# A state-space stage with its loop in another order: later adds and scales, side work ahead of the products, another head

## The chip, the cores and the metric
The kernel runs on one core of one Trainium2 chip. The metric is the device time of one execution in microseconds (us). The five engines (TensorE, VectorE, ScalarE, GpSimd, SyncE) each run their own list of instructions in order and wait for one another on semaphores.

## What is computed
Four residual layers over `x` of 4 x 512 x 128 (float32), each behind a layer norm: attention, a routed FFN (top 1 of 8 experts), a state-space layer, a routed FFN (top 2). The change is in the third layer alone:
```python
xp = x @ W_in;  x_gate, x_in = jnp.split(xp, 2, axis=-1)      # 128 -> 2 x 256
x_in = silu(x_gate) * x_in
x_in = causal depthwise conv over time (4 taps) + conv_b
delta = softplus(x @ W_delta + b_delta);  Bm = x @ W_B;  Cm = x @ W_C   # 256; 16; 16
def step(h, (d_t, b_t, c_t, xt)):                              # h: 256 x 16 states
    h = exp(d_t[..., None] * A) * h + (d_t * xt)[..., None] * b_t[:, None, :]
    return h, einsum('bn,bdn->bd', c_t, h)
y = ys + D * x_in;  return y @ W_out                           # 256 -> 128
```

## The kernel before
`program` runs `attention`, `routed_ffn`, `state_space`, `routed_ffn`; between them all engines meet at a barrier. `state_space` has 4 batches of 512 tokens (`S`), each as 4 tiles of 128 tokens (`TT`), and the 256 inner channels in two halves. Time lies along the columns, so one scan instruction of VectorE does all 512 time steps of one of the 16 states for both halves. The loop has 64 steps (`N_STEPS`): step i is state n = i % 16 of batch b = i // 16. One step is

- GpSimd `inflow` = `dx` * b_n (L1322), up to 4 steps ahead of the scan (`AHEAD`); b_n comes by a DMA that spreads one row of `b_kept` in HBM over all partitions (L1205)
- ScalarE `decay` = exp(`rate` * A_n), for each half, into PSUM, 2 buffers (L1437)
- VectorE: the scan (L1287) into `state`, 3 buffers
- TensorE `outputs_of(i)`: 16 matmul records that make `z` = state times `w_out`, in PSUM, 2 buffers (L1504). It waits until step i - 2 has been taken out of its buffer
- z times c_n is summed in one of two ways. For n in `BY_DVE` VectorE's `add(i)` puts it on `x_sb` (4 instructions, L1276). For n in `BY_ACT` ScalarE's `scale(i)` puts it into `scaled` (4 instructions, L1410), and TensorE's `gather(i)` adds that to the PSUM sum `acc` (L1524). At the batch's end VectorE's `residual` adds `acc` to `x_sb` (L1244).

Before, VectorE's add is one step behind its scan, ScalarE's scale two steps behind its decay, and TensorE takes `outputs_of(i)` first, then `gather(i - 2)` and side work.

Side work prepares the next batch during the loop: the jobs of `PREPARE`, which TensorE does at the steps named in `PE_SIDE` (transposed tokens `xnT`; projections `b`, `c`, `gate`, `delta`, `x`; convolutions `conv` as matmuls with diagonal `taps`, two taps in one step and two in the next). All go through one PSUM bank, `misc`, so each job waits until the one before it has been emptied. The emptying is in the `side` tables: on ScalarE `tokens_turned` (L1342), `b_out` (L1349), `c_out` (L1357), `gate_in` (a copy, L1364), `gates` (silu, L1368), `sizes` (relu and abs, L1375 and L1379), `softs` (exp and ln, L1385 and L1389), `convolved` (L1397); on VectorE `gated` (gate * x, L1230) and `rates` (L1236). GpSimd's `drive` makes `dx` = rate * xc (L1306). The functions exp, silu and ln each load a table on ScalarE (ACT_TABLE_LOAD) when another one was used before.

Ahead of the loop stands the head, which does the same jobs for batch 0, with five PSUM banks in turn.

Of the kernel before, what the change touches and what calls it, by code (L numbers as in the profile page):

```python
# [15 lines left out]
P = 128  # L16
# [1076 lines left out]
def state_space(nc, x_sb, C):  # L1093
# [4 lines left out]
    with ExitStack() as ctx:  # L1098
# [15 lines left out]
        xc = sb("xc", [P, 2, HALVES, S])  # L1114
        size, soft = sb("size", [P, HALVES, S]), sb("soft", [P, HALVES, S])
        rate, dx = sb("rate", [P, 2, HALVES, S]), sb("dx", [P, 2, HALVES, S])
        b_rows = sb("b_rows", [DS, 2, S])
        c_cols = sb("c_cols", [P, 2, TT, DS])
        b_all = sb("b_all", [P, AHEAD, S])
# [23 lines left out]
        mv, rstd, stats_of, std_of, rstd_of = layer_norm_stats(nc, ctx, "m", x_sb)  # L1143
        rstd_all = sem("rstd_all")
        N_STEPS = B * DS
        BY_ACT = (2, 4, 6, 8, 10, 12, 14)
        BY_DVE = tuple(n for n in range(DS) if n not in BY_ACT)
        SKIP_AT = RESIDUAL_AT = 1

        PREPARE = [("xnT", 0), ("b", 0), ("c", 0), ("gate", 0), ("gate", 1), ("delta", 0), ("delta", 1), ("x", 0),
                   ("x", 1), ("conv", 0), ("conv", 1)]
        PE_SIDE = {0: [0], 1: [1, 2], 2: [3], 3: [4], 4: [5], 5: [6], 6: [7], 7: [8], 8: [9], 10: [10]}
        banks = [misc] + [decay[:, k, half, :] for k in range(2) for half in range(HALVES)]
        uses = [(job, half, 0) for job, half in PREPARE]
        for i in range(N_STEPS):
            b, n = divmod(i, DS)
            if b + 1 < B:
# [14 lines left out]

        def bank_number(k):

            return k % len(banks) if k < len(PREPARE) else 0

        def bank(job, half, b):
            return banks[bank_number(use(job, half, b))][:]  # L1180
# [27 lines left out]
        def normalise(eng, b):  # L1208
            if b:
                eng.wait_ge(misc_full, use("xnT", 0, b - 1) + 1)  # L1210
            for t in range(b * TT, (b + 1) * TT):
                last = eng.tensor_scalar(xn[:, t % TT, :], x_sb[:, t, :], mv[:, t, 0:1],
                                         rstd[:, t:t + 1], ALU.subtract, ALU.mult)
            last.then_inc(xn_ready, 1)

        @block.vector
        def _(dve):
            nc.vector.memset(xi[:, :, 0:DC - 1], 0.0).then_inc(consts_ready, 1)
            stats_of(dve, 0, TT)
            rstd_of(dve, 0, TT)  # L1220
            def full(job, half, b):
                dve.wait_ge(misc_full, use(job, half, b) + 1)

            def gated(b, half):

                dve.wait_ge(gate_ready, b + 1)
                full("x", half, b)
                if b:
                    full("conv", half, b - 1)
                nc.vector.tensor_tensor(xi[:, half, DC - 1:], gate[:, half, :], bank("x", half, b),  # L1230
                                        ALU.mult).then_inc(xi_ready, 1)

            def rates(b):
                dve.wait_ge(soft_ready, b + 1)
                dve.wait_ge(ramp_ready, HALVES * (b + 1))
                nc.vector.tensor_tensor(rate[:, b % 2, :, :], rate[:, b % 2, :, :], soft[:], ALU.add  # L1236
                                        ).then_inc(rate_ready, 1)

            def residual(b):

                dve.wait_ge(acc_psum, len(BY_ACT) * (b + 1))
                dve.wait_ge(added, by_dve(DS * b + DS - 1))
                xb = x_sb[:, b * TT:(b + 1) * TT, :]
                nc.vector.tensor_tensor(xb, acc[:].rearrange("p (n d) -> p n d", n=TT), xb,  # L1244
                                        ALU.add).then_inc(x_done, 1)

            normalise(nc.vector, 0)
            stats_of(dve, TT, NT)
            rstd_of(dve, TT, NT)
            dve.sem_inc(rstd_all, 1)  # L1250
            for half in range(HALVES):
                gated(0, half)
            dve.wait_ge(a_exp, 1)
            nc.vector.tensor_scalar(a_neg[:], a_neg[:], -1.0, None, ALU.mult).then_inc(consts_ready, 1)
            for half in range(HALVES):

                nc.vector.tensor_scalar(w_skip[:, half, :], w_out[:, half, :], skip[:, half:half + 1], None,
                                        ALU.mult).then_inc(consts_ready, 1)
            normalise(nc.vector, 1)
            dve.wait_ge(consts_ready, 4)  # L1260
            rates(0)
            dve.wait_ge(xc_ready, HALVES)
            nc.vector.memset(decay[:, :, :, 0:1], 0.0).then_inc(zeros_ready, 1)

            side = {8: [(gated, 0)], 9: [(gated, 1)], 11: [(rates,)]}

            def add(i):

                b, n = divmod(i, DS)
                dve.wait_ge(z_psum, i + 1)  # L1270
                dve.wait_ge(c_ready, b + 1)
                if n:
                    dve.wait_ge(added, by_dve(i) - TT)
                for t in range(TT):
                    xt = x_sb[:, b * TT + t, :]
                    nc.vector.scalar_tensor_tensor(out=xt, in0=z[:, i % 2, t * P:(t + 1) * P],  # L1276
                                                   scalar=c_cols[:, b % 2, t, n:n + 1], in1=xt,
                                                   op0=ALU.mult, op1=ALU.add).then_inc(added, 1)

            for i in range(N_STEPS):  # L1280
                b, n = divmod(i, DS)
                dve.wait_ge(inflow_ready, i + 1)
                dve.wait_ge(decay_ready, i + 1)
                if i >= 3:
                    dve.wait_ge(z_psum, i - 2)

                nc.vector.tensor_tensor_scan(state[:, i % 3, :, :].rearrange("p h t -> p (h t)"),  # L1287
                                             decay[:, i % 2, :, :].rearrange("p h t -> p (h t)"),
                                             inflow[:, i % AHEAD, :, :].rearrange("p h t -> p (h t)"),
                                             0.0, ALU.mult, ALU.add).then_inc(state_ready, 1)  # L1290
                if b + 1 < B:
                    for job, *args in side.get(n, ()):
                        job(b + 1, *args)
                if i and (i - 1) % DS in BY_DVE:
                    add(i - 1)
                if n == RESIDUAL_AT and b:
                    residual(b - 1)
            add(N_STEPS - 1)
            residual(B - 1)

        @block.gpsimd
        def _(pool):
# [7 lines left out]
            for half in range(HALVES):  # L1310
                for k in range(DC):

                    nc.gpsimd.tensor_scalar(taps[:, half, k, :], ident[:], conv_w[:, half, k:k + 1], None,
                                            ALU.mult).then_inc(taps_ready, 1)
            drive(0)
            for i in range(N_STEPS):
                b, n = divmod(i, DS)
                k = i % AHEAD
# [13 lines left out]
        def _(act):  # L1332
# [79 lines left out]

            tokens_turned(0)
            std_of(act, TT, NT)
            b_out(0)
            c_out(0)
            for half in range(HALVES):
                gate_in(0, half)
            gates(0)
            nc.scalar.activation(a_neg[:], a_log[:], ACT.Exp).then_inc(a_exp, 1)  # L1420
            for half in range(HALVES):
                sizes(0, half)
            softs(0)
            for half in range(HALVES):
                convolved(0, half)
            side = {3: [(tokens_turned,)], 4: [(b_out,), (c_out,)], 5: [(gate_in, 0)], 6: [(gate_in, 1), (gates,)],
                    7: [(sizes, 0)], 8: [(sizes, 1)], 10: [(softs,)], 12: [(convolved, 0)], 14: [(convolved, 1)]}
            act.wait_ge(zeros_ready, 1)
            act.wait_ge(consts_ready, 4)
            for i in range(N_STEPS):  # L1430
                b, n = divmod(i, DS)
                if n == 0:
                    act.wait_ge(rate_ready, b + 1)
                if i >= 2:
                    act.wait_ge(state_ready, i - 1)
                for half in range(HALVES):
                    last = nc.scalar.activation(decay[:, i % 2, half, 1:], rate[:, b % 2, half, 1:], ACT.Exp,  # L1437
                                                scale=a_neg[:, half, n:n + 1])
                last.then_inc(decay_ready, 1)
                if b + 1 < B:  # L1440
                    for job, *args in side.get(n, ()):
                        job(b + 1, *args)
                if i >= 2 and (i - 2) % DS in BY_ACT:
                    scale(i - 2)
            scale(N_STEPS - 2)

        @block.tensor
        def _(pe):
# [36 lines left out]
                if end == DC:  # L1485
                    last.then_inc(misc_full, 1)

            for job, half in PREPARE[:-HALVES]:
                project(job, half, 0)
            pe.wait_ge(taps_ready, HALVES * DC)  # L1490
            pe.wait_ge(consts_ready, 1)
# [34 lines left out]

            for i in range(N_STEPS):
                b, n = divmod(i, DS)
                outputs_of(i)
                if i >= 2 and (i - 2) % DS in BY_ACT:  # L1530
                    gather(i - 2)
                if n == SKIP_AT:
                    skipped(b)
                if b + 1 < B:
# [6 lines left out]
                    for j in PE_SIDE.get(n - 1, ()):  # L1541
                        job, half = PREPARE[j]
                        if job == "conv":
                            convolve(half, b + 1, 2, DC)
            gather(N_STEPS - 2)

# [77 lines left out]
```

## Time and profile before
| | us |
|---|---|
| median of 3 runs | 780.29 (779.0 to 783.38) |
| the profiled execution, its own time | 779.98 |
| its span, first to last instruction | 778.2 |
| state-space stage in it | 353 to 609.09 |
| ... first scan of batch 0, 1, 2, 3 starts at | 382.16, 442.41, 500.07, 559.13 |

Over the span TensorE's matmuls are busy 77%, VectorE 65%, ScalarE 49%, GpSimd 46%. These shares are means over four stages with different limits, so the stage has to be read by itself. "Idle before" of a row is the time the engine stood before it, and the arrow names what ended it.

### The profile page before, as it was taken

To read this page: it belongs to the slowest core of one execution; us is meant where nothing else is said; L and a number is where in the kernel's file an instruction comes from. 1 tells how busy PE (TensorE), PEld (TensorE's weight loads), DVE (VectorE), ACT (ScalarE), POOL (GpSimd) and SP (SyncE) were. 2 spreads that over 40 slices of the span, in tenths; PEclk is the share of its full clock that TensorE was granted. 3 is DMA by queue.
4 is the path that set the end of the run, shared out by engine and by line. 5 is a ranking of instruction groups with operands and counts; after the bars stand their busy time and mean duration, and the time that the engine had idled before them with its cause. 6 is when DMAs were issued, how large, how long until landed. Compare 5 with 4: busy or idle time off the path is not lost. (4 is left out here: it accounts for less than half of the span.)

```text
span 778.2 us, 12879 instructions
## 1 busy us (share of the span) xinstructions
PE 597.5 (77%) x4469; PEld 448.9 (58%) x4469; DVE 504.2 (65%) x965; ACT 380.0 (49%) x770; POOL 358.4 (46%) x251
## 2 busy tenths in 40 slices
PE   2287999999984578756589988989988646888880
PEld 0144555565552568652366776766777536877770
DVE  7468687777634555424477987987999675544443
ACT  2025666655664133324777578578566312333332
POOL 6204040140000057742586786874785004777771
PEclk9999999999999579996799999999999756999996
DMA  2704022040000711122132132132130250111125
GB/s 89 197 3 162 2 93 73 12 155 3 3 2 14 285 31 45 47 73 72 38 98 66 56 91 77 55 93 68 56 103 24 77 221 27 45 47 46 46 45 172
DMA packets 43876, 56.63 MB, mean 73 GB/s; under 512 B 5104, under 2 KB 31024, under 8 KB 43824
## 3 DMA queue, kind: packets, MB, share of 16 engines
q1 hardware_dynamic: 38976, 46.57, 18.7%
q0 software_dynamic: 4608, 9.19, 4.3%
q8 instruction: 30, 0.49, 0.3%
q14 instruction: 22, 0.18, 0.1%
q10 hardware_dynamic: 240, 0.20, 0.1%
HBM read 35.81 MB, written 7.34 MB: 55 GB/s over the span
## 5 line engine op out<-in xcount | busy, mean ns | idle before, releaser
L1322 POOL TENSOR_TENSOR m_inflow<-m_dx,m_b_all 128x1024 f32<-128x1024 f32 x64 | 151.7, 2392 | 40.5 <-DVE m_state L1287 40.0
L1504 PEld LDWEIGHTS m_z<-pack_later_f,m_state 128*128 128x128 f32 x1024 | 125.4, 197 | 44.3 <-issue 35.4
L986 POOL DMA_INDIRECT f_xs<-f_tokens,f_token x62 | 69.0, 1113 | 177.1 <-DVE f_token L867 158.8
L1287 DVE TENSOR_TENSOR_SCAN m_state<-m_decay,m_inflow 128x1024 f32<-128x1024 f32 x64 | 144.2, 2277 | 5.9 <-POOL m_inflow L1322 4.8
L1504 PE MATMUL m_z<-pack_later_f,m_state 128*128 128x128 f32 x1024 | 129.7, 282 | 16.5 <-DVE m_state L1287 16.5
L350 DVE TENSOR_REDUCE a_row_max<-a_mx 128x2 f32<-128x256 f32 (+3 forms) x128 | 102.4, 820 | 46.5 <-PE a_mx L635 46.1
L491 ACT ACTIVATE a_probs<-a_st 128x512 f32<-128x512 f32 x160 | 91.8, 596 | 67.9 <-PE a_st L607 66.0
L1437 ACT ACTIVATE m_decay<-m_rate,m_a_neg 128x511 f32<-128x511 f32 x128 | 82.6, 689 | 30.1 <-DVE m_state L1287 29.9
L1000 POOL DMA_INDIRECT f_pair_y<-f_y,f_pair x62 | 68.3, 1102 | 30.6 <-ACT f_y L958 19.0
L633 PE MATMUL a_mx<-a_KA,a_QA 96*128 96x128 bf16 (+3 forms) x256 | 67.3, 316 | 17.5 <-DMA a_QA<-a_parts 13.2
L897 DVE TENSOR_TENSOR f_hid<-f_sg,f_p_u 128x384 f32<-128x384 f32 x62 | 34.4, 554 | 71.4 <-PE f_p_u L1063 71.4
L605 PE MATMUL a_st<-a_QA,a_KA 99*128 99x512 bf16 (+3 forms) x256 | 65.7, 302 | 7.3 <-ACT a_probs L491 7.1
L890 DVE COPY f_w_now<-f_w_all 128x1152 f32 x62 | 48.1, 777 | 23.6 <-issue 16.5
L1276 DVE SCALAR_TENSOR_TENSOR x_sb<-m_z,m_c_cols,x_sb 128x128 f32<-128x128 f32 x144 | 40.4, 343 | 28.6 <-PE m_z L1504 28.4
L234 POOL TENSOR_TENSOR a_rest<-a_feat,a_parts 128x512 f32<-128x512 f32 x12 | 14.4, 1201 | 90.2 <-DVE a_parts L340 90.2
L1063 PE MATMUL f_p_g<-f_xsT,f_w_now 128*128 128x128 f32 x372 | 55.6, 288 | 0.0
L635 PE MATMUL a_mx<-pack_first_bf 128*128 128x128 bf16 x256 | 53.9, 229 | 0.0
L1063 PE MATMUL f_p_u<-f_xsT,f_w_now 128*128 128x128 f32 x372 | 53.7, 283 | 0.0
L1072 PE MATMUL f_p_y<-f_w_now,f_hid 128*128 128x128 f32 x372 | 52.6, 278 | 0.9 <-ACT f_y L958 0.9
L946 ACT COPY f_xsT<-f_p_turn 128x128 f32<-128x128 f32 x62 | 16.4, 265 | 73.8 <-PE f_p_turn L1052 73.8
L1063 PEld LDWEIGHTS f_p_g<-f_xsT,f_w_now 128*128 128x128 f32 x372 | 49.0, 201 | 0.7 <-DVE f_hid L897 0.2
L1063 PEld LDWEIGHTS f_p_u<-f_xsT,f_w_now 128*128 128x128 f32 x372 | 48.7, 200 | 0.0
(205 smaller groups left out, 973.6 us busy)
## 6 DMA issues: line engine op xcount, KB each, us to landing
m_b_all<-m_b_kept SPq DMA_DIRECT2D x64, 256.0 KB, 3.2
f_w_all<-in_f_w SPq DMA_DIRECT2D x16, 576.0 KB, 7.7
a_QA<-a_parts SPq DMA_DIRECT2D x44, 128.0 KB
a_KA<-a_parts SPq DMA_DIRECT2D x44, 128.0 KB
f_back<-f_pair_y SPq DMA_DIRECT2D x12, 256.0 KB, 4.1
f_tokens<-f_xn SPq DMA_DIRECT2D x8, 256.0 KB, 2.3
x_sb<-in_x SPq DMA_DIRECT2D x4, 256.0 KB, 4.6
out<-x_sb SPq DMA_DIRECT2D x4, 256.0 KB, 2.4
```

Source lines behind the costliest of these rows:

```text
L350: nc.vector.reduce_max(row_max[:, q % 2, r, 2 * p:2 * p + 2], mx[:, m % 2, :, 0:P * (r + 1)], AX_X).then_inc(mx_read, 1)
L491: nc.scalar.activation(dst, src, ACT.Exp).then_inc(exp_done, 1)
L605: mm(out, KA[0:ROWS + 3, b % 2, h, j * P:(j + 1) * P], QA[0:ROWS + 3, b % 2, h, j * P:S], start=True, stop=False)
L633: mm(mx[:, m % 2, a, 0:P * (r + 1)], QA[0:ROWS, b % 2, h, tiles[r]], KA[0:ROWS, b % 2, h, 0:P * (r + 1)], start=True, stop=False)
L635: last = mm(mx[:, m % 2, a, tiles[r]], ident_b[:], mask_q[:], start=False, stop=True)
L986: nc.gpsimd.indirect_dma_start(xs[:, s % RING, :], None, tokens, bass.IndirectOffsetOnAxis(ap=token[:, s:s + 1], axis=0)).then_inc(xs_in[s ...
L1000: nc.gpsimd.indirect_dma_start(pair_y, bass.IndirectOffsetOnAxis(ap=pair[:, s:s + 1], axis=0), y[:, s % RING, :], None).then_inc(y_out[s % ...
L1063: last = mm(to[:, k, c:c + P], w_now[:, r, w0 + c:w0 + c + P], xsT[:, k, :], start=True, stop=True)
L1287: nc.vector.tensor_tensor_scan(state[:, i % 3, :, :].rearrange("p h t -> p (h t)"), decay[:, i % 2, :, :].rearrange("p h t -> p (h t)"), i ...
L1322: nc.gpsimd.tensor_tensor(inflow[:, k, :, :], dx[:, b % 2, :, :], b_all[:, k, :] .rearrange("p (o t) -> p o t", o=1) .broadcast_to([P, HAL ...
L1437: last = nc.scalar.activation(decay[:, i % 2, half, 1:], rate[:, b % 2, half, 1:], ACT.Exp, scale=a_neg[:, half, n:n + 1])
L1504: last = mm(z[:, i % 2, t * P:(t + 1) * P], state[:, i % 3, half, t * P:(t + 1) * P], w_out[:, half, :], start=(half == 0), stop=(half == ...
```

## The change
- The loop: VectorE adds two steps behind its scan (`DVE_LAG`), ScalarE scales three behind its decay (`ACT_LAG`); TensorE does the gather of step i - 2, the skip product and the side work ahead of `outputs_of(i)`; the states summed by ScalarE are 4, 8, 10 to 14 instead of the even ones; the jobs b and c go from the first to the last of a batch's preparation, and the side tables move with them.
- The head: gates are projected first, b and c after x; silu reads PSUM directly, one half at a time, and a one-column silu ahead of it loads its table; `w_skip` and the normalisation of batch 1 stand ahead of the gating on VectorE; VectorE, not GpSimd, makes `dx` of batch 0.

```diff
-        BY_ACT = (2, 4, 6, 8, 10, 12, 14)
+        BY_ACT = (4, 8, 10, 11, 12, 13, 14)
-        SKIP_AT = RESIDUAL_AT = 1
+        DVE_LAG, ACT_LAG, GATHER_LAG = 2, 3, 2
+        RESIDUAL_AT, SKIP_AT = 1, 2
-        PREPARE = [("xnT", 0), ("b", 0), ("c", 0), ("gate", 0), ("gate", 1), ("delta", 0), ("delta", 1), ("x", 0),
-                   ("x", 1), ("conv", 0), ("conv", 1)]
-        PE_SIDE = {0: [0], 1: [1, 2], 2: [3], 3: [4], 4: [5], 5: [6], 6: [7], 7: [8], 8: [9], 10: [10]}
+        PREPARE = [("xnT", 0), ("gate", 0), ("gate", 1), ("delta", 0), ("delta", 1), ("x", 0), ("x", 1),
+                   ("conv", 0), ("conv", 1), ("b", 0), ("c", 0)]
+        PE_SIDE = {0: [0], 1: [1], 2: [2], 3: [3], 4: [4], 5: [5], 6: [6], 7: [7], 9: [8], 11: [9], 12: [10]}
+        HEAD = PREPARE[:7] + PREPARE[9:] + PREPARE[7:9]
...
             def gated(b, half):
-                dve.wait_ge(gate_ready, b + 1)
+                if b:
+                    dve.wait_ge(gate_ready, b)
+                else:
+                    dve.wait_ge(gate_copied, half + 1)
...
+            dve.wait_ge(rate_ready, 1)
+            nc.vector.tensor_tensor(dx[:, 0, :, :], rate[:, 0, :, :], xc[:, 0, :, :], ALU.mult).then_inc(dx_ready, 1)
-            side = {8: [(gated, 0)], 9: [(gated, 1)], 11: [(rates,)]}
+            side = {6: [(gated, 0)], 7: [(gated, 1)], 10: [(rates,)]}
...
-                if i and (i - 1) % DS in BY_DVE:
-                    add(i - 1)
+                if i >= DVE_LAG and (i - DVE_LAG) % DS in BY_DVE:
+                    add(i - DVE_LAG)
...
-            drive(0)
+            pool.wait_ge(dx_ready, 1)
...
-            b_out(0)
-            c_out(0)
+            act.wait_ge(consts_ready, 1)
+            nc.scalar.activation(table[:], xi[:, 0, 0:1], ACT.Silu)
             for half in range(HALVES):
-                gate_in(0, half)
-            gates(0)
+                full("gate", half, 0)
+                nc.scalar.activation(gate[:, half, :], bank("gate", half, 0), ACT.Silu).then_inc(gate_copied, 1)
...
             softs(0)
+            b_out(0)
+            c_out(0)
...
-            side = {3: [(tokens_turned,)], 4: [(b_out,), (c_out,)], 5: [(gate_in, 0)], 6: [(gate_in, 1), (gates,)],
-                    7: [(sizes, 0)], 8: [(sizes, 1)], 10: [(softs,)], 12: [(convolved, 0)], 14: [(convolved, 1)]}
+            side = {2: [(tokens_turned,)], 3: [(gate_in, 0)], 4: [(gate_in, 1), (gates,)], 5: [(sizes, 0)],
+                    6: [(sizes, 1)], 8: [(softs,)], 10: [(convolved, 0)], 12: [(convolved, 1)], 13: [(b_out,)],
+                    14: [(c_out,)]}
...
-                if i >= 2 and (i - 2) % DS in BY_ACT:
-                    scale(i - 2)
+                if i >= ACT_LAG and (i - ACT_LAG) % DS in BY_ACT:
+                    scale(i - ACT_LAG)
...
-                outputs_of(i)
-                if i >= 2 and (i - 2) % DS in BY_ACT:
-                    gather(i - 2)
+                if i >= GATHER_LAG and (i - GATHER_LAG) % DS in BY_ACT:
+                    gather(i - GATHER_LAG)
                 if n == SKIP_AT:
                     skipped(b)
...
+                outputs_of(i)
```

## Rows read from the trace of the kernel before
**Rows 1.** Busy time by stretch, one line a batch: us, then each engine
```profile
core 0: us, PE busy (x) PEld busy (x) DVE busy (x) ACT busy (x) POOL busy (x), PEclk, DMA share, GB/s
382.16:442.41 60.25, 53.27 (x310) 41.17 (x310) 46.66 (x51) 40.86 (x76) 45.48 (x22) 0.91 0.24 73
442.41:500.07 57.66, 52.47 (x328) 39.91 (x328) 48.18 (x57) 42.03 (x78) 43.60 (x22) 1.00 0.25 75
500.07:559.13 59.06, 53.86 (x328) 40.75 (x328) 48.18 (x57) 42.03 (x78) 40.57 (x18) 0.97 0.25 73
559.13:609.09 49.96, 43.06 (x304) 35.22 (x304) 47.46 (x59) 27.38 (x58) 32.93 (x15) 1.00 0.21 61
```
**Rows 2.** Waits of the second batch: us in total, times, longest us
```profile
DVE x_sb L1276 <- PE m_z L1504: 7.9, 6, 2.1
...
PE m_misc L1474 <- ACT m_size L1379: 2.6, 1, 2.6
```
**Rows 3.** Timeline of VectorE at the end: start us, us, engine, line, operation
```profile
597.15 4.46 DVE L1287 TENSOR_TENSOR_SCAN m_state<-m_decay,m_inflow 128x1024 f32<-128x1024 f32 x2
601.65 1.13 DVE L1276 SCALAR_TENSOR_TENSOR x_sb<-m_z,m_c_cols,x_sb 128x128 f32<-128x128 f32 x4
602.69 2.28 DVE L1287 TENSOR_TENSOR_SCAN m_state<-m_decay,m_inflow 128x1024 f32<-128x1024 f32 x1
607.17 1.13 DVE L1276 SCALAR_TENSOR_TENSOR x_sb<-m_z,m_c_cols,x_sb 128x128 f32<-128x128 f32 x4 [2.21 <-PE m_z L1504]
```
**Rows 4.** Timeline of TensorE's matmuls, first and second batch
```profile
384.50 3.78 PE L1504 MATMUL m_z<-pack_later_f,m_state 128*128 128x128 f32 x16 [8.02 <-DVE m_state L1287]
...
409.31 1.73 PE L1474 MATMUL m_misc<-m_xnT,pack_later_f 128*128 128x512 f32 x2 [2.58 <-ACT m_size L1379]
...
460.59 1.95 PE L1504 MATMUL m_z<-pack_later_f,m_state 128*128 128x128 f32 x16
462.37 1.02 PE L1524 MATMUL m_acc<-m_scaled,pack_first_f 128*128 128x512 f32 x2
463.23 1.02 PE L1474 MATMUL m_misc<-m_xnT,pack_later_f 128*128 128x512 f32 x2
...
468.62 1.13 PE L1474 MATMUL m_misc<-m_xnT,pack_later_f 128*128 128x512 f32 x2 [2.58 <-ACT m_size L1379]
...
487.00 1.88 PE L1484 MATMUL m_misc<-m_xi,m_taps 128*128 128x512 f32 x4
```
**Rows 5.** Stretches behind TensorE's wait in the first and second batch, columns as above
```profile
410.00:412.00 2.00, 2.00 (x8) 1.48 (x7) 1.92 (x2) 1.38 (x3) 2.00 (x3) 0.50 0.19 56
...
469.00:471.00 2.00, 2.00 (x15) 1.61 (x14) 1.92 (x2) 1.97 (x4) 2.00 (x4) 1.00 0.26 84
```
**Rows 6.** Timeline of ScalarE around silu in the second batch
```profile
460.79 0.58 ACT L1364 COPY m_gate<-m_misc 128x512 f32<-128x512 f32 x1
...
462.69 1.06 ACT L1368 ACTIVATE m_gate<-m_gate 128x1024 f32<-128x1024 f32 x1
463.65 1.12 ACT L1410 ACTIVATE m_scaled<-m_z,m_c_cols 128x128 f32<-128x128 f32 x4
464.79 1.28 ACT L1437 ACT_TABLE_LOAD   x1
466.08 1.30 ACT L1437 ACTIVATE m_decay<-m_rate,m_a_neg 128x511 f32<-128x511 f32 x2
467.32 0.67 ACT L1375 ACTIVATE m_rate<-m_misc,pack_later_f 128x512 f32<-128x512 f32 x1
```
**Rows 7.** Timeline of the head, all engines
```profile
369.38 3.67 PE L1484 MATMUL m_decay<-m_xi,m_taps 128*128 128x512 f32 x8 [0.42 <-DVE m_xi L1230]
...
375.91 1.23 DVE L1236 TENSOR_TENSOR m_rate<-m_rate,m_soft 128x1024 f32<-128x1024 f32 x1 [4.23 <-ACT m_soft L1389]
...
377.36 2.34 POOL L1306 TENSOR_TENSOR m_dx<-m_rate,m_xc 128x1024 f32<-128x1024 f32 x1 [19.30 <-ACT m_xc L1397]
```
**Rows 8.** Time to landing of the store of b (L1201), then its loads (L1205)
```profile
DMA to landing us min/median/max: 1.6/3.1/3.6
...
DMA to landing us min/median/max: 3.0/3.2/4.4
```

More of the change, by code:

```diff
@@ L1116, in state_space @@
         rate, dx = sb("rate", [P, 2, HALVES, S]), sb("dx", [P, 2, HALVES, S])
+        table = sb("table_silu", [P, 1])
         b_rows = sb("b_rows", [DS, 2, S])
@@ L1145, in state_space @@
         N_STEPS = B * DS
-        BY_ACT = (2, 4, 6, 8, 10, 12, 14)
+        BY_ACT = (4, 8, 10, 11, 12, 13, 14)
         BY_DVE = tuple(n for n in range(DS) if n not in BY_ACT)
-        SKIP_AT = RESIDUAL_AT = 1
-        PREPARE = [("xnT", 0), ("b", 0), ("c", 0), ("gate", 0), ("gate", 1), ("delta", 0), ("delta", 1), ("x", 0),
-                   ("x", 1), ("conv", 0), ("conv", 1)]
-        PE_SIDE = {0: [0], 1: [1, 2], 2: [3], 3: [4], 4: [5], 5: [6], 6: [7], 7: [8], 8: [9], 10: [10]}
+        DVE_LAG, ACT_LAG, GATHER_LAG = 2, 3, 2
[3 more added lines that the diff above has]
+        PE_SIDE = {0: [0], 1: [1], 2: [2], 3: [3], 4: [4], 5: [5], 6: [6], 7: [7], 9: [8], 11: [9], 12: [10]}
         banks = [misc] + [decay[:, k, half, :] for k in range(2) for half in range(HALVES)]
-        uses = [(job, half, 0) for job, half in PREPARE]
+        HEAD = PREPARE[:7] + PREPARE[9:] + PREPARE[7:9]
+        uses = [(job, half, 0) for job, half in HEAD]
         for i in range(N_STEPS):
@@ L1175, in bank_number @@
         def bank_number(k):
-            return k % len(banks) if k < len(PREPARE) else 0
+            return k % len(banks) if k < len(HEAD) else 0
         def bank(job, half, b):
@@ L1251, in _ @@
             for half in range(HALVES):
+                nc.vector.tensor_scalar(w_skip[:, half, :], w_out[:, half, :], skip[:, half:half + 1], None,
+                                        ALU.mult).then_inc(consts_ready, 1)
+            normalise(nc.vector, 1)
+            for half in range(HALVES):
                 gated(0, half)
@@ L1254, in _ @@
             nc.vector.tensor_scalar(a_neg[:], a_neg[:], -1.0, None, ALU.mult).then_inc(consts_ready, 1)
[L1255 to L1259, printed above, removed]
             dve.wait_ge(consts_ready, 4)
@@ L1293, in _ @@
                         job(b + 1, *args)
-                if i and (i - 1) % DS in BY_DVE:
-                    add(i - 1)
+                if i >= DVE_LAG and (i - DVE_LAG) % DS in BY_DVE:
+                    add(i - DVE_LAG)
                 if n == RESIDUAL_AT and b:
                     residual(b - 1)
-            add(N_STEPS - 1)
+            for i in range(N_STEPS - DVE_LAG, N_STEPS):
+                if i % DS in BY_DVE:
+                    add(i)
             residual(B - 1)
@@ L1442, in _ @@
                         job(b + 1, *args)
-                if i >= 2 and (i - 2) % DS in BY_ACT:
-                    scale(i - 2)
-            scale(N_STEPS - 2)
+                if i >= ACT_LAG and (i - ACT_LAG) % DS in BY_ACT:
+                    scale(i - ACT_LAG)
+            for i in range(N_STEPS - ACT_LAG, N_STEPS):
+                if i % DS in BY_ACT:
+                    scale(i)
         @block.tensor
@@ L1486, in convolve @@
                     last.then_inc(misc_full, 1)
-            for job, half in PREPARE[:-HALVES]:
+            for job, half in HEAD[:-HALVES]:
                 project(job, half, 0)
@@ L1544, in _ @@
                             convolve(half, b + 1, 2, DC)
-            gather(N_STEPS - 2)
+                outputs_of(i)
+            for i in range(N_STEPS - GATHER_LAG, N_STEPS):
+                if i % DS in BY_ACT:
+                    gather(i)
 def program(nc, A, out):
```

## The prediction
> **What bounds the kernel now.** I read the busy times by stretch first, with the stretches cut at the first scan of each batch [rows 1]. The changed stage runs from 353 to 609.09 us: a head of 29 us, then batches of 60.25, 57.66, 59.06 and 49.96 us. In none of the first three is an engine busy all the time, while in the last batch, which prepares no successor, VectorE is busy 47.5 of 50 us. So the last batch is bound by VectorE's work and the other three by waits between engines.
>
> The waits of the second batch say which [rows 2]: VectorE stands 7.9 us before its adds for the product `z` of that same step, because `add(i - 1)` is issued right after scan i, and TensorE has only just been given state i-1 or is still on side work. TensorE itself stands 2.6 us for ScalarE to empty the bank `misc`.
>
> The floors per batch. A scan costs VectorE 2.2 us (a pair 4.46 to 4.50) and an add group 1.04 (from 601.65 to 602.69) [rows 3]. 16 scans, 9 adds, and about 3 us of residual, gating and rate give 35 + 9.4 + 3 = 47.4 us. For TensorE I take steps from start to start, since a row's last 0.16 us lies under its successor (462.37 to 463.23 is 0.86 for a row of 1.02) [rows 4]. A `z` is then 1.78, a gather 0.86, a projection 0.86, half a convolution 1.72. 16 x 1.78 + 7 x 0.86 + 1.8 (skip, the same 16 matmuls as a z) + 4 x 1.72 + 6 x 0.86 + 3 x 0.9 (xnT, b, c) = 51.1 us. So with a successor to prepare a batch can't go below 51 us, and TensorE, not VectorE, is the floor. The batch of 57.66 has 6.6 us above it.
>
> **The change, part by part.**
>
> *Loop order.* VectorE adds two steps late, ScalarE scales three steps late, and TensorE does gather and side work ahead of the z. VectorE's number of adds and ScalarE's of scales per batch stay (9 and 7), so no engine has less to do; only waits can go. I stepped the queues through a batch with the durations above. A z(i) may start once add(i - 2) or scale(i - 2) is done. For an add that is 3.4 us after scan i starts (2.2 + 1.04 + 0.15), and the next add that needs it comes two scans later, at least 5.5 us on. The side work (0.86 to 1.72 us) fits in between. The 7.9 us of VectorE's waits therefore go. What is late next is TensorE's own order: from step 8 to step 2 of the next batch it is dense in my stepping. In steps 10 to 14, where all five are scaled by ScalarE, it needs 2.64 us a step and VectorE only 2.2, so VectorE waits there instead, without cost, since TensorE is the floor.
>
> *One gap stays on TensorE.* It needs the bank emptied between gate 1 and delta 1. After gate 1 ScalarE copies it (0.6), loads a table, does silu (1.06), loads a table back (1.28) and makes a decay (1.30): 6.6 us in the trace from 460.79 to 467.38, of which a scale of 1.12 that no longer stands there, so 5.5; then relu and abs, 1.3 until TensorE is released (467.32 to 468.62) [rows 6]. That is 6.8, plus 0.16 of tail. TensorE has z, delta 0, z to do meanwhile, 4.4 us. Gap: 2.6 us, as long as today's. The smaller waits of today (0.3 to 0.8) I keep at 0.2 in all. A batch: 51.1 + 2.6 + 0.2 = 53.9.
>
> Here the trace has the table load at 1.28 us, with the next activation 0.01 us behind it (464.79 to 466.08) [rows 6]. The Trainium skill, page "ScalarE: Activation LUTs", section "What ACT_TABLE_LOAD costs", counts 1.38 us of drain to every switch beside the load, 2.66 in all. This trace shows no such drain, and by that rule the two switches in the gap would make each batch 2.8 us longer.
>
> *First batch.* TensorE comes to it idle: z0 starts 2.4 after the scan and runs 3.78 at half speed [rows 4]; gate 0, z1, skip, gate 1 follow, so gate 1 is done at 11.5 and scan 5 starts at 17.05. In the later batches, where TensorE arrives late, this takes 19.4. So 53.9 - 2.3 = 51.6.
>
> *Last batch.* Same work on VectorE up to scan 15: 43.6 us as now. The tail gets longer. Today it is 6.4 (602.69 to 609.09, the add at 607.17 waiting for z) [rows 3]. After: the gathers of 12 and 13 stand ahead of z15, so z15 ends 6.3 us after scan 15 starts; add 1.13, and the residual after gather 14, together 8.3. So 51.8, a loss of 1.9.
>
> *The clock.* After the 2.58 us gap in the first batch the clock was 0.50 (1.2 GHz), in the second, after the same gap, 1.00 (2.4 GHz) [rows 5], and the third shows 0.97 as its mean [rows 1]. A projection was 1.73 instead of 1.13 [rows 4], and the third batch is 1.4 us longer than the second [rows 1]. With TensorE as the bound I count 1.6 a time, twice in three: 3.3.
>
> *The head.* Silu from PSUM isn't in the trace. From above it is the row over 1024 columns (1.06) [rows 6], from below the copy out of PSUM (0.58), which I take, as it has the same 512 columns. Either is hidden: the gates are projected first, from 358.3 at the slow clock, so silu is done near 362.6, while x, the fifth and sixth projection, isn't there before 366. The table load stands ahead of the first silu, also under the projections. The convolutions need all of x and dense TensorE work from 358.3; today they wait only 0.42 for the gate [rows 7]. So the silu part, with its table, is worth no more than these 0.4 to 0.5. b and c move behind x on TensorE and behind the soft part on ScalarE. With the first convolution at 368.9 the drive can start at 376.85 instead of 377.36. VectorE then makes the first drive in 1.2 (as the rate add of the same shape, 1.23 [rows 7]) where GpSimd takes 2.34: 1.1. On VectorE nothing is queued behind it except scan 0, which needs it anyway. Head: -1.6.
>
> *DMAs.* b_rows is now copied at step 13, not 4 (in the head at 370.5, not 360.8). The store takes up to 3.6 us to land and a load up to 4.4 [rows 8]. In the head, 370.5 + 3.1 + 3.2 = 376.8 is before the 378 at which GpSimd can begin; bad values (8.0) would cost 0.5. In the loop, step 13's copy leads to the first inflow some 1 us later than needed, scans 0 and 1 move by 1, and TensorE, which has 3 us of other work ahead of that z, hides it.
>
> **Sum.** Loop: 51.6 + 53.9 + 53.9 + 51.8 + 3.3 = 214.5, against 60.25 + 57.66 + 59.06 + 49.96 = 226.9: -12.4. Head -1.6. Together -14.0 against the profiled execution's 779.98: 766. Its time is 0.3 below the median of 780.29, and I leave that out. The second FFN behind the stage isn't touched.
>
> **Rivals.**
> - *The gap closes or the clock stays up.* Batches at the floor of 51.3 and no slow clock: 766 - 3.3 - 3 x 2.6 = 755. For it: the gap is a difference of two sums, and the second batch kept its clock. Against: the ScalarE chain is all measured rows. 0.12.
> - *ScalarE's chain is longer than stepped*, by 2.8 a batch, from switches, or from gates and soft parts that hold up decays: 766 + 8.4 = 774. Against: the rows show 1.28 and no more. The ScalarE page's figure would give this. 0.12.
> - *The waits only move.* The single bank and the gathers, which now stand ahead of z and hold it until ScalarE has scaled, give back what the lag saves; batches stay near 57.7, the head gains 1.6, the tail loses 1.9: 780. For it: one bank serves all side jobs. Against: z(i) needs scale(i - 2) anyway. 0.09.
> - *Slower: the ladder at steps 10 to 15.* Convolution 1 -> xc -> b -> b_rows -> scale 10 -> gather 10 -> c -> c_cols -> scale 11 -> decay 15 -> scan 15: each waits for the one before across engines. My stepping gives 8.9 us, and TensorE's other work covers 2.8 more. If each of its nine hops costs 1.1 more than I have, 10 a batch, it is 3 x (10 - 2.8) = 22 longer: 788. It decides from 7.5 us a batch on, where it eats the 14. For it: the ladder is all one-deep. Against: hops in the rows are 0.04 to 0.15. 0.05.
>
> The forecast has 0.58; 0.04 is left for small gains between. The range: 755 (floor) to 776, past the longer chain, holds 0.58 + 0.12 + 0.12. The bounds of silu and of the DMAs move it by 0.5 and lie inside. A measurement tells 0.5% (3.9 us) from no change: faster 0.86, same 0.08, slower 0.06.
>
> **What would show it.** Middle batches of 53 to 55.5 us; VectorE's wait before its adds under 2 us a batch; TensorE dense but for one wait of 2 to 3 us on `size`; scan 15 to the end of the stage near 8.3; the first scan 27.3 us after the stage's first instruction instead of 28.9; the drive at 1.2 on VectorE. I am wrong if TensorE waits for `scaled` ahead of gathers by more than 1 us a batch, if GpSimd waits for b_all after step 15 by more than 3, or if the clock falls more often than once a batch.

## The result, and the profile after
The changed kernel takes 761.73 us (median of 4, 760.43 to 765.51) against 781.48 for the kernel before beside it: a ratio of 0.9762, interval 0.973 to 0.9794. The profiled execution took 761.93, where the forecast, built on the one of before, was 766.

Busy time by stretch, cut at the first scan of each batch as in [rows 1]:
```profile
core 0: us, PE busy (x) PEld busy (x) DVE busy (x) ACT busy (x) POOL busy (x), PEclk, DMA share, GB/s
354.81:380.78 25.97, 18.34 (x46) 8.12 (x46) 11.30 (x52) 17.93 (x27) 7.05 (x10) 0.82 0.12 42
380.78:433.10 52.32, 47.56 (x288) 37.10 (x289) 46.34 (x52) 38.40 (x70) 44.23 (x22) 0.93 0.27 82
433.10:488.18 55.08, 52.67 (x330) 40.84 (x329) 48.04 (x58) 41.53 (x79) 43.17 (x22) 0.97 0.24 78
488.18:541.75 53.57, 51.16 (x330) 39.89 (x329) 47.83 (x58) 41.58 (x79) 40.76 (x18) 1.00 0.28 80
541.75:593.57 51.82, 44.23 (x324) 37.92 (x322) 47.02 (x59) 28.86 (x66) 34.68 (x15) 1.00 0.21 62
```
No engine got less work; in the third batch TensorE is busy 51.2 of 53.6 us, and 2.4 is what is left, one wait. The second batch before, at full clock as well, had it busy 52.5 of 57.7 [rows 1]. That it is busy longer there for the same instructions comes from short stalls, which lie inside the rows (without any, the same instructions take 50.7 us in both, as counted under gates_add_first). The remaining wait is seen in the second batch on TensorE's timeline, where the clock also fell behind it (2.08 and 2.56 us for rows of 1.02 and 1.95):
```profile
448.94 1.95 PE L1519 MATMUL m_z<-pack_later_f,m_state 128*128 128x128 f32 x16
453.30 2.08 PE L1489 MATMUL m_misc<-m_xnT,pack_later_f 128*128 128x512 f32 x2 [2.41 <-ACT m_size L1389]
455.17 2.56 PE L1519 MATMUL m_z<-pack_later_f,m_state 128*128 128x128 f32 x16
```
VectorE's side of the turn from batch 0 to 1, and the end of the stage, against [rows 3]:
```profile
438.12 1.13 DVE L1284 SCALAR_TENSOR_TENSOR x_sb<-m_z,m_c_cols,x_sb 128x128 f32<-128x128 f32 x4 [0.26 <-PE m_z L1519]
...
452.15 2.29 DVE L1295 TENSOR_TENSOR_SCAN m_state<-m_decay,m_inflow 128x1024 f32<-128x1024 f32 x1 [2.47 <-POOL m_inflow L1332]
...
578.67 8.83 DVE L1295 TENSOR_TENSOR_SCAN m_state<-m_decay,m_inflow 128x1024 f32<-128x1024 f32 x4
591.65 1.13 DVE L1284 SCALAR_TENSOR_TENSOR x_sb<-m_z,m_c_cols,x_sb 128x128 f32<-128x128 f32 x4 [4.14 <-PE m_z L1519]
```
The adds' waits of 7.9 us in the second batch are down to 0.3. The row at 452.15 is one to read with care: it names GpSimd, whose inflow for this scan had long been done; ScalarE's decay, the other thing that the scan waits for, ended at 452.06:
```profile
449.47 1.28 ACT L1450 ACT_TABLE_LOAD   x1
450.76 1.30 ACT L1450 ACTIVATE m_decay<-m_rate,m_a_neg 128x511 f32<-128x511 f32 x2
```
The last of the four scans begins 6.55 us into the row at 578.67, and the stage ends 8.35 us later. The head, the rows that answer to [rows 7]:
```profile
369.21 3.68 PE L1499 MATMUL m_decay<-m_xi,m_taps 128*128 128x512 f32 x8
...
377.10 1.22 DVE L1271 TENSOR_TENSOR m_dx<-m_rate,m_xc 128x1024 f32<-128x1024 f32 x1 [4.29 <-issue]
...
378.40 20.87 POOL L1332 TENSOR_TENSOR m_inflow<-m_dx,m_b_all 128x1024 f32<-128x1024 f32 x9 [18.84 <-DVE m_dx L1271]
```
Counted from the stage's first instruction (353.32 before, 354.81 after), the convolutions start at 14.4 instead of 16.06, and the first scan at 25.97 instead of 28.84.

### The profile page after: what moved, and what is told of

Read it like the earlier page. It is cut to its first block and busy times, and to the rows that moved or that the text cites. A ratio compares the mean times of both kernels' runs of the same rounds, so it can differ in the third digit from the quotient of the medians.

```text
span 760.1 us, 12878 instructions
## 1 busy us (share of the span) xinstructions
PE 590.9 (78%) x4469; PEld 448.2 (59%) x4469; DVE 503.6 (66%) x966; ACT 377.4 (50%) x770; POOL 354.9 (47%) x250
## 5 line engine op out<-in xcount | busy, mean ns | idle before, releaser
L986 POOL DMA_INDIRECT f_xs<-f_tokens,f_token x62 | 66.5, 1072 | 178.5 <-DVE f_token L867 160.3
L605 PE MATMUL a_st<-a_QA,a_KA 99*128 99x512 bf16 (+3 forms) x256 | 67.4, 309 | 6.9 <-ACT a_probs L491 6.7
L234 POOL TENSOR_TENSOR a_rest<-a_feat,a_parts 128x512 f32<-128x512 f32 x12 | 14.4, 1200 | 88.7 <-DVE a_parts L340 88.7
L607 PE MATMUL a_st<-pack_first_bf 128*128 128x128 bf16 x256 | 48.7, 224 | 0.0
```

The costliest lines, as they stand in the source:

```text
L605: mm(out, KA[0:ROWS + 3, b % 2, h, j * P:(j + 1) * P], QA[0:ROWS + 3, b % 2, h, j * P:S], start=True, stop=False)
L986: nc.gpsimd.indirect_dma_start(xs[:, s % RING, :], None, tokens, bass.IndirectOffsetOnAxis(ap=token[:, s:s + 1], axis=0)).then_inc(xs_in[s ...
```

## The experiments
The table gives each run's ratio to the kernel before, and from its profile the first scan after the stage's start, the four batches, and TensorE's clock in the head. All times in us. "Clock rises at" is the time from the stage's start at which the granted clock goes from 0.50 to 1.00.

| kernel | ratio (95%) | first scan | batches | clock rises at |
|---|---|---|---|---|
| before | 1 | 28.84 | 60.25, 57.66, 59.06, 49.96 | 12.0 |
| changed | 0.9762 (0.973 to 0.9794) | 25.97 | 52.32, 55.08, 53.57, 51.82 | 9.5 |
| loop_alone | 0.9811 (0.9763 to 0.9858) | 28.95 | 52.54, 55.44, 53.32, 51.83 | 12.9 |
| head_alone | 0.9946 (0.9921 to 0.997) | 26.16 | 60.50, 60.66, 59.33, 49.96 | 9.9 |
| dve_lag | 0.9948 (0.9923 to 0.9973) | 29.23 | 59.77, 57.98, 57.98, 49.14 | 13.5 |
| outputs_first | 1.0152 (1.0118 to 1.0187) | 25.67 | 63.33, 64.80, 65.13, 52.93 | 8.9 |
| b_c_first | 0.9814 (0.9773 to 0.9856) | 27.91 | 53.20, 55.20, 55.23, 51.82 | 13.3 |
| drive_gpsimd | 0.9828 (0.9789 to 0.9867) | 27.58 | 51.88, 53.87, 54.91, 51.82 | 10.2 |
| gates_later | 0.981 (0.9765 to 0.9855) | 25.64 | 54.44, 55.76, 54.16, 51.82 | 8.8 |
| gates_later_4 | 0.9839 (0.9801 to 0.9877) | 25.73 | 55.02, 56.20, 56.20, 51.82 | 9.0 |
| gates_add_first | 0.9729 (0.9692 to 0.9766) | 26.04 | 52.07, 53.29, 53.30, 51.83 | 9.6 |
| tail_even | 0.9766 (0.9724 to 0.9809) | 25.90 | 52.27, 55.19, 53.44, 49.24 | 9.3 |
| both | 0.9692 (0.9653 to 0.9732) | 25.90 | 52.02, 53.40, 53.19, 49.23 | 9.3 |

The clock also falls inside some batches for a few us. Where one of two neighbouring batches has such a fall and the other has none, the one with it is 1.0 to 2.1 us longer, so a comparison of batches has to look at the clock as well. Of the three batches that prepare another it fell in the first and third of before, in the second of the changed kernel, of loop_alone and of tail_even, in the third of drive_gpsimd, in the first two of gates_later, in all three of head_alone, dve_lag, b_c_first and gates_later_4, twice in each of outputs_first, and in none of gates_add_first and `both`.

**loop_alone.** The head's edits undone:
```diff
-        HEAD = PREPARE[:7] + PREPARE[9:] + PREPARE[7:9]
+        HEAD = PREPARE[:1] + PREPARE[9:] + PREPARE[1:9]
```
and the head's instructions on VectorE, ScalarE and GpSimd as before.

> The new loop with the head of before (b and c projected first, gates copied and then silu over 1024 columns, drive on GpSimd). My theory (the loop and the head are separate gains, 14.1 and 2.9 us in the profile of the changed kernel): some 2.9 us slower than the changed kernel, so 0.982 of before, with batches of 52 to 55 us. Rival (the head's gain is the clock's and not the order's): the first scan comes 25 to 26 us after the stage begins here too.

0.9811, first scan at 28.95, batches as in the changed kernel. The two parts are separate; the rival falls.

**head_alone.** The new head before the old loop.

> The old loop with the new head. Theory: the first scan some 26 us after the stage's first instruction instead of 28.8, the batches 58 to 60 us as before; 0.996 of before, hardly told from no change. Rival (an earlier start is lost again in the loop, as the waits there are tied to something else): same as before within 0.1%.

0.9946, first scan at 26.16. The batches are the old ones but for the second, 60.66 against 57.66, with the same idle time on TensorE (5.19) and a lower clock:
```profile
439.01:499.67 60.66, 55.47 (x328) 42.06 (x328) 48.16 (x57) 42.03 (x78) 43.63 (x22) 0.94 0.27 71
```
So the loop's waits don't take back the start that was gained, though in this one execution, the slowest of eight, the clock did. The two ratios multiply to 0.9758, the changed kernel's 0.9762.

**dve_lag.** In the kernel before:
```diff
-                if i and (i - 1) % DS in BY_DVE:
-                    add(i - 1)
+                if i >= 2 and (i - 2) % DS in BY_DVE:
+                    add(i - 2)
...
```


> The kernel before with one edit: VectorE's adds two steps behind its scan instead of one; ScalarE, TensorE, side tables and the split of the states stay. Theory (VectorE's 7.9 us of waits a batch are an effect of the add being issued too early, but TensorE's order then holds z): VectorE's waits before adds fall under 2 us a batch, and the batches come down by 1 to 3 us, because TensorE still stands for scales, side work and sizes; 0.99 of before. Rival (VectorE's wait is the whole loss): batches of 53 to 54, 0.983.

VectorE's waits before its adds are gone altogether in the second batch, and the batch is no shorter than before, 57.98 against 57.66. These are its waits now, and the batch:
```profile
DVE m_state L1287 <- ACT m_decay L1439: 6.0, 3, 2.8
...
DVE m_state L1287 <- issue: 2.1, 1, 2.1
DVE m_xi L1230 <- issue: 2.0, 1, 2.0
```
```profile
441.82:499.80 57.98, 53.67 (x328) 41.60 (x328) 47.81 (x58) 42.08 (x79) 43.67 (x22) 0.97 0.26 74
```
Most of the wait moved from z to decay. The second batches aren't alike, as the clock fell in this one (0.97) and not in that of before (1.00): TensorE's idle time went from 5.19 to 4.31, and its busy time from 52.47 to 53.67. In the first and third batch it fell both times, and they gained 0.5 and 1.1 us. The longest wait in the list was not the loss, and the rival falls. The theory's 1 to 3 us a batch holds at its lower end at best; the ratio is 0.5%.

**outputs_first.** In the changed kernel:
```diff
                 b, n = divmod(i, DS)
+                outputs_of(i)
                 if i >= GATHER_LAG and (i - GATHER_LAG) % DS in BY_ACT:
...
-                outputs_of(i)
```


> The changed kernel with one edit undone: TensorE does z of step i first, then gather, skip and side work, as before. Theory (with z waiting for the scan in front, TensorE stands idle while side work that could run is queued behind it; it is the bound, so each such wait counts): the middle batches 1 to 3 us longer, 0.982 to 0.988 of before. Rival (the lags alone do it and TensorE's order is indifferent): equal to the changed kernel, 0.976.

Right in direction, far off in size: batches of 63 to 65, slower than the kernel before. TensorE is busy 55.5 of 64.8 us in the second batch. It stands 6.9 us for what z waits for (3.9 for adds, 3.0 for scales), with a projection or a convolution queued behind z, and 2.4 for sizes as before:
```profile
467.24 1.12 PE L1489 MATMUL m_misc<-m_xnT,pack_later_f 128*128 128x512 f32 x2 [2.41 <-ACT m_size L1389]
469.46 3.30 PE L1519 MATMUL m_z<-pack_later_f,m_state 128*128 128x128 f32 x16 [1.09 <-DVE x_sb L1284]
472.55 1.46 PE L1489 MATMUL m_misc<-m_xnT,pack_later_f 128*128 128x512 f32 x2
...
476.50 1.02 PE L1489 MATMUL m_misc<-m_xnT,pack_later_f 128*128 128x512 f32 x2
479.39 3.03 PE L1519 MATMUL m_z<-pack_later_f,m_state 128*128 128x128 f32 x16 [1.88 <-DVE x_sb L1284]
```
A later add makes z later, and every job behind it. With the later adds and scales in place the order on TensorE is worth 10 us a batch (64.8 against 55.1): 6.9 of waits, and 2.8 of busy time, as the clock fell twice in the batch and not once. How the gain of the change divides isn't shown by this: the new order without the lags wasn't run, nor were the new split of the states and b and c last undone on their own.

**b_c_first.** The changed kernel with `HEAD` of loop_alone, and `b_out(0)`, `c_out(0)` ahead of silu.

> The changed kernel with b and c projected first in the head again, ahead of the gates. In the changed kernel the clock rose 9.4 us after the stage began, before 12.0. Theory (the eight small matmuls of c, 16 columns each, in front keep the clock down longer, and that is the 1.3 us by which I undersized the head): the first scan comes 1.2 to 2 us later, 27.2 to 28 us after the stage begins, with the clock rising at some 12. Rival (the clock's rise falls where it falls, whatever is first): 26 us and 9.4.

First scan at 27.91, clock rising at 13.3. In the four heads with b and c in front the clock rose at 12.0 to 13.5, in the nine with the gates in front at 8.8 to 10.2, with none between. The single microseconds around the rise, before and then after:
```profile
363.32:364.32 1.00, 1.00 (x2) 0.34 (x1) 0.00 (x0) 0.41 (x1) 0.00 (x0) 0.50 0.32 123
364.32:365.32 1.00, 1.00 (x2) 0.34 (x1) 0.00 (x0) 0.18 (x1) 0.00 (x0) 0.50 0.84 313
365.32:366.32 1.00, 1.00 (x4) 0.48 (x3) 0.00 (x0) 0.74 (x2) 0.00 (x0) 1.00 0.94 358
```
```profile
362.81:363.81 1.00, 1.00 (x2) 0.35 (x2) 0.64 (x3) 0.87 (x3) 0.00 (x0) 0.50 0.00 0
363.81:364.81 1.00, 1.00 (x3) 0.38 (x2) 0.00 (x0) 0.98 (x2) 0.00 (x0) 0.77 0.00 0
364.81:365.81 1.00, 1.00 (x4) 0.43 (x3) 0.00 (x0) 0.99 (x3) 0.00 (x0) 1.00 0.00 0
```
(The row of before at 365.32 is 12 us after its stage's start, the one of after at 363.81 is 9.) The rival falls. The first scan is 1.9 later for a clock 3.8 later, half of it, as it should be when work runs at half speed. What in the order does it stays open. The later rise goes with the 16-column matmuls of c and the 16-wide product of b, and also with the first loads of b, which run just then (DMA share 0.32 to 0.94 in the rows of before, 0.00 in those of after); none of these was tried alone.

**drive_gpsimd.** The first `dx` on GpSimd again.

> The changed kernel with the first drive on GpSimd again. Theory: nothing stands beside the drive, so the first scan comes 1.1 us later (2.34 against 1.22), 27.1 us after the stage begins, all else alike; 0.9775 of before. Rival (the first inflow waits for the DMA of b anyway): no change.

First scan 1.6 later, not 1.1; the clock rose 0.7 to 0.8 later in this execution, which by the half speed makes an estimated 0.4 of it. The rest, 1.2, is near the drive's 1.1. The whole run's ratio can't show that much.

**gates_later.** In the changed kernel:
```diff
-        BY_ACT = (4, 8, 10, 11, 12, 13, 14)
+        BY_ACT = (2, 8, 10, 11, 12, 13, 14)
-            side = {6: [(gated, 0)], 7: [(gated, 1)], 10: [(rates,)]}
+            side = {6: [(gated, 0), (gated, 1)], 10: [(rates,)]}
-                 ... 4: [(gate_in, 1), (gates,)], 5: [(sizes, 0)], 6: [(sizes, 1)], ...
+                 ... 4: [(gate_in, 1)], 5: [(sizes, 0)], 6: [(sizes, 1), (gates,)], ...
```


> The changed kernel with silu of the next batch taken out of TensorE's way: ScalarE does it at step 6 behind both sizes, not at step 4 ahead of the decay and the sizes; VectorE gates both halves at step 6; state 2 and not 4 is summed by ScalarE. Theory (TensorE is the bound of the three middle batches, and its one wait of 2.4 us for sizes is the only thing above its work): that wait goes, no clock is lost behind it, and the three batches take 50.5 to 52 us; some 5 to 8 us less than the changed kernel in all, 0.966 to 0.969 of before. Rival (ScalarE's chain of loads, silu and decay sets the pace wherever it stands): the batches stay at 53 to 55, 0.976.

No gain: 0.981, and batches of 54.2 to 55.8 where 50.5 to 52 were expected. The wait for sizes went, and its place was taken by another, TensorE first and then VectorE:
```profile
456.85 1.13 PE L1489 MATMUL m_misc<-m_xnT,pack_later_f 128*128 128x512 f32 x2
459.85 3.62 PE L1519 MATMUL m_z<-pack_later_f,m_state 128*128 128x128 f32 x16 [1.87 <-DVE x_sb L1284]
```
```profile
456.10 0.69 DVE L1236 TENSOR_TENSOR m_xi<-m_gate,m_misc 128x512 f32<-128x512 f32 x1 [2.17 <-ACT m_gate L1378]
458.06 0.69 DVE L1236 TENSOR_TENSOR m_xi<-m_gate,m_misc 128x512 f32<-128x512 f32 x1 [1.27 <-PE m_misc L1489]
458.67 1.12 DVE L1284 SCALAR_TENSOR_TENSOR x_sb<-m_z,m_c_cols,x_sb 128x128 f32<-128x128 f32 x4
```
The add of step 4 stands on VectorE behind both gatings, these behind silu, and z of step 6 needs that add.

**gates_later_4.** The same with state 4 left to ScalarE.

> As gates_later, but state 4 stays with ScalarE, so its scale stands behind silu and two table loads, and its gather ahead of the projection of x. Theory (each thing that TensorE must wait for in order counts in full): about 3 us more a batch than gates_later, so no better than the changed kernel, 0.976 of before. Rival (one gather is not on the path): equal to gates_later.

0.9839, and the wait is now for the gather, 2.96 us in the second batch. By its profile it is 0.4 to 0.6 us a batch worse than gates_later in the first two, and 2.0 in the third, where its clock fell and the other's didn't. That is less than the 3 expected, as gates_later kept a wait of its own.

**gates_add_first.** gates_later with VectorE's add ahead of its side job:
```diff
+                if i >= DVE_LAG and (i - DVE_LAG) % DS in BY_DVE:
+                    add(i - DVE_LAG)
                 if b + 1 < B:
                     for job, *args in side.get(n, ()):
                         job(b + 1, *args)
-                if i >= DVE_LAG and (i - DVE_LAG) % DS in BY_DVE:
-                    add(i - DVE_LAG)
```


> gates_later with one more edit: VectorE does its add of step i - 2 ahead of the side job, not behind it. In gates_later TensorE's wait had moved from sizes (2.4 us) to add 4 (1.9 us), which stood on VectorE behind both gatings, and these behind silu. Theory (TensorE is the bound; it will stand only where an in-order queue holds what it needs): the wait shrinks to about 1 us in all, the clock stays up, the middle batches take 51.5 to 53 us, 3 to 7 us less in all than the changed kernel, 0.969 to 0.972 of before. Rival (something else holds the pace at 54, and waits only move): 0.976 to 0.981 again.

Batches of 52.07, 53.29, 53.30, and 0.9729. TensorE's waits over all three batches:
```profile
PE m_z L1519 <- DVE m_state L1295: 5.4, 1, 5.4
PE m_z L1519 <- DVE x_sb L1284: 2.0, 3, 0.7
PE m_acc L1539 <- ACT m_scaled L1420: 1.8, 3, 0.6
```
The first is the wait for the first scan. The rest is 1.3 a batch instead of 2.4, and the three batches gained 0.25, 1.8 and 0.3. The 1.8 is the batch in which the changed kernel's clock fell. So 1.1 us less of listed waits is worth only 0.3 where the clock is alike, and the expectation (batches of 51.5 to 53, 3 to 7 us less in all, 0.969 to 0.972) was missed: it came to 2.3 less. The list leaves short stalls out, which the rows count as busy. A z of 1.78 from start to start takes 1.96 here:
```profile
507.21 1.95 PE L1519 MATMUL m_z<-pack_later_f,m_state 128*128 128x128 f32 x16
509.17 1.13 PE L1489 MATMUL m_misc<-m_xnT,pack_later_f 128*128 128x512 f32 x2
```
With each matmul of the third batch counted at its usual time to the next one's start, TensorE's work is 50.7 us in either kernel. What is above it is 2.85 in the changed kernel (53.57) and 2.58 here (53.30). The ratio's interval overlaps the changed kernel's. The sum of the three batches doesn't: 158.7 here and 158.6 in `both`, against 160.7 to 163.6 in the five kernels with the changed loop in them. Most of that is the clock, which fell in none of these six batches and in seven of those fifteen.

**tail_even.** In the changed kernel, for the last batch alone:
```diff
+        LAST = (1, 3, 5, 7, 9, 11, 13)
+        acts = lambda b: LAST if b == B - 1 else BY_ACT
```
with each test of `BY_ACT` going by `acts(b)`.

> The changed kernel, where the last batch alone has the states 1, 3, 5, 7, 9, 11, 13 summed by ScalarE in place of 4, 8, 10 to 14. Theory (that batch is VectorE's work, and its tail of 8.3 us is longer than the 6.4 of before because gathers stand ahead of the last z): the last batch comes from 51.8 to near 49.8, the others unchanged; 0.9735 of before. Rival (the tail is set by the chain scan, z, add, residual whatever is split): 51.8 again.

The last batch came to 49.24, 2.6 less, and its tail to 6.79; the others moved by 0.13 at most. The rival falls. The ratio, 0.9766, doesn't resolve it.

**both.**

> gates_add_first and tail_even together. If both hold and add: middle batches of 51.5 to 53, a last one of 49.8, 5 to 9 us less than the changed kernel, 0.966 to 0.970 of before. If neither: 0.976.

0.9692 (0.9653 to 0.9732), 756.59 us. By the batches the gains add: the first three are those of gates_add_first, the last that of tail_even. All four of its runs (754.59 to 758.18) are below all four of the changed kernel (760.43 to 765.51). Its middle batches are 53.40 and 53.19 us with TensorE busy 52.05 and 51.85, so a little above the 53 that was expected.

## Why the prediction was right, and where it missed
- *What bounds the kernel.* Right. After the change TensorE is the floor of the three batches that prepare another, its sum of 51.1 us against 51.2 busy in the third; VectorE is that of the last. outputs_first shows it from one side: one edit of TensorE's order gave it 6.9 us more of waits in a batch, and the batch grew by these and the clock. From the other side it is shown less well: at a like clock gates_add_first took only 0.3 us of late starts away, and the batch fell by as much.
- *One gap stays.* Right in place (sizes, between gate 1 and delta 1), and 2.41 where 2.6 was forecast. Batch 53.9 against 53.57; the other small waits, put at 0.2, are gone. The table load was 1.28 again, and the next activation began 0.01 behind it. By the 1.38 us of drain that the Trainium skill ("ScalarE: Activation LUTs", "What ACT_TABLE_LOAD costs") counts to each switch, an estimate for the gap's two switches is 2.8 us more a batch; the trace shows no such time, and the measurement decides.
- *First batch.* 51.6 against 52.32; the term was 0.7 short, and where it went isn't resolved.
- *Last batch and its tail.* 51.8 against 51.82, 8.3 against 8.35. That this part would get slower is shown by tail_even, which takes it back.
- *The clock in the loop.* Mis-sized: the term was 3.3, for two falls of 1.6 (3.2 by itself) in three batches; it fell once, and the batch is 1.5 longer than the next. That a fall comes in about every second such batch is what the five kernels with this loop show (seven of fifteen), so the one in three of this execution is partly luck.
- *The head.* Mis-sized: 1.6 against 2.9. The step "the convolutions need all of x and dense TensorE work from 358.3" took the time at which the clock rises as fixed. It rose 2.5 us earlier with the gates in front, which at half speed is an estimated 1.3, what was missing, and b_c_first shows that the order does this. The drive was sized well (1.22), and silu took 1.31 for both halves, hidden.
- *DMAs.* GpSimd waited 4.5 to 5.0 us a batch for b, more than the 3 that I had named as a sign of error. But it stood early, with its inflow done 0.7 before the scan at 433.10, and scans 0 and 1 didn't move at all: the store landed in 1.6 and not 3.1 us. That sign was badly chosen: a wait of an engine that is ahead costs nothing. The forecast that the late copy moves scans 0 and 1 by 1 us was wrong, though it carried no term.
- *Outside the stage.* Not in the sum: the stage began 1.5 later, and the second FFN took 166.5 instead of 169.1. Over the thirteen profiles it takes 165.7 to 169.1 behind the ten new loops and 169.1 to 169.8 behind the three old ones. The change doesn't touch its code; whether it gains by what stands ahead stays open.

The terms add up: loop -14.1 for -12.4, head -2.9 for -1.6, outside -1.1 for 0, and 18.1 for 14.0 in all. The mechanism of the loop held; the two terms that were off by more than a microsecond are the clock in the loop and the head, both of them TensorE's clock, and both off to the same side.

## What to carry to other kernels
Sum each engine's work for one period before ranking waits: the engine with the largest sum sets the floor, and only its own idle time is worth removing; a wait elsewhere, however long, mostly moves (dve_lag). Count that engine's late starts and not only its listed waits, and look at the clock before comparing two batches (gates_add_first). On in-order queues put work that is ready ahead of work that waits, and when an item is made later on one engine, look at what then stands behind it on the next (outputs_first, gates_later).

## What the runs showed of the hardware
- With eight 16-column matmuls and the small b first (four kernels), TensorE's clock went from 1.2 to 2.4 GHz 12.0 to 13.5 us into the stage, with 512-column projections first (nine kernels) at 8.8 to 10.2, though the engine shows as busy in both (1.00 of each microsecond above). The loads of b differ as well.
- Behind gaps of the same 2.4 us the clock fell in the second batch of the changed kernel, and not in the first or the third; in seven of fifteen such batches over five kernels. With no wait above 0.7 us behind a batch's first z (gates_add_first, `both`) it fell in none of six; with one of 1.9 (gates_later) in two of three.
- A store of 32 KB landed in 1.6 us with no other transfer in its queue, and in 3.1 behind a 256 KB load [rows 8]; after the change all four are of the first kind:
```profile
DMA to landing us min/median/max: 1.6/1.6/1.8
```
